# A third slot for the ring of scan states, in the padded input buffer of the convolution

## What was changed

The ring becomes three slots, `ring0`, the first 2048 columns of `padded`, and `ring1`, so state s waits for the sum of state s - 3. States 1, 4, 7, 10 and 13 use `padded`. Its pads are zeroed once more by GpSimd in each turn but the last, after the sum of state 14 is issued (which has waited for the sum of state 13), and ScalarE's copies into `padded` wait for that zeroing. In the last turn the second weight chunk, which goes to `padded`, is loaded after the sum of state 13 has landed, where it was loaded ahead of the turn.

```diff
-            ring = [ring0, ring1]
+
+            ring = [flat(t) for t in (ring0, padded, ring1)]
+            ring[1] = ring[1][:, 0:NI * S]
...
-            pads_zero = sem("pads_zero")
+            pads_zero = signal("pads_zero", 1)
...
                 quant_load(sp, 0, w_blocks[:, 0:CH])
-                sp.wait_ge(*conv_step(B - 1, TAPS - 1))
+                turn(B - 1, 0, False, True)
+                sp.wait_ge(*summed(B - 1, 16 * (NS - 2)))
                 quant_load(sp, 1, w_blocks[:, CH:2 * CH])
-                turn(B - 1, 0, False, True)
...
                         act.wait_ge(*inp_done(b, k + 1))
+                        act.wait_ge(*pads_zero(b, 1))
                         copy(padded[:, 2 * k:2 * k + 2, TAPS - 1:], sc_slot("inp", k)).then_inc(inp_evac.sem, 1)
...
-                    if s >= 2:
-                        dve.wait_ge(*summed(i, 16 * (s - 1)))
-                    V.tensor_tensor(ring[s % 2][:, :, :], du[:, :, :], BC[:, :].unsqueeze(1).broadcast_to([P, NI, S]), ALU.mult)\
+                    if s >= 3:
+                        dve.wait_ge(*summed(i, 16 * (s - 2)))
+                    V.tensor_tensor(by_rows(ring[s % 3]), du[:, :, :], BC[:, :].unsqueeze(1).broadcast_to([P, NI, S]), ALU.mult)\
                         .then_inc(fed.sem, 1)
...
-                    r = ring[s % 2][:, :, :].rearrange("p m l -> p (m l)")
+                    r = ring[s % 3]
...
-                        G.tensor_tensor(ring[s % 2][:, :, :], ring[s % 2][:, :, :],
+                        G.tensor_tensor(by_rows(ring[s % 3]), by_rows(ring[s % 3]),
                                         c_sb[:, s % 2, :].unsqueeze(1).broadcast_to([P, NI, S]), ALU.mult).then_inc(weighed.sem, 1)
...
-                        pool.dma_start(y[:, :, :], ring[s % 2][:, :, :], accum_op=ALU.add).then_inc(summed.sem, 16)
+                        pool.dma_start(flat(y), ring[s % 3], accum_op=ALU.add).then_inc(summed.sem, 16)
+                        if s == NS - 2 and not last_turn:
+                            G.memset(padded[:, :, 0:TAPS - 1], 0.0).then_inc(pads_zero.sem, 1)
```

More of the change, by code:

```diff
@@ L202, in pb, with flat, by_rows @@
                 return mem.enter_context(nc.psum_tensor(name, shape, dt))
+            def flat(t):
+                return t[:, :, :].rearrange("p a b -> p (a b)")
+            def by_rows(t):
+                return t.rearrange("p (m l) -> p m l", m=NI)
             w_in_sb = sb("w_in_sb", [P, ND, 2 * CQ + KR])
@@ L276, in decoder_kernel @@
             BC = pb("BC", [P, S])
-            def flat(t):
-                return t[:, :, :].rearrange("p a b -> p (a b)")
             (quant_load, quant_measure, quant_scale, quant_move, quant_round, quant_code, quant_turn, quant_place,
@@ L1095, in _ @@
                 qr_moved.open(dve)
-                dve.wait_ge(pads_zero, 1)
+                dve.wait_ge(*pads_zero(0, 1))
                 def convolution(i, b):
@@ L1287, in _ @@
                 G.memset(mhalf[:, :], -0.5).then_inc(consts, 1)
-                G.memset(padded[:, :, 0:TAPS - 1], 0.0).then_inc(pads_zero, 1)
+                G.memset(padded[:, :, 0:TAPS - 1], 0.0).then_inc(pads_zero.sem, 1)
                 pool.wait_ge(consts, 1)
```

## The computation

```python
x = jnp.einsum('bld,ed->bel', hidden_states, in_proj_w)
xc = jax.lax.conv_general_dilated(x, conv_w, window_strides=(1,), padding=[(d_conv - 1, 0)],
                                  feature_group_count=d_inner, dimension_numbers=('NCH', 'OIH', 'NCH'))   # d_conv = 4
x = silu(xc + conv_b[None, :, None])
...
def step(state, inp):
    d, b, c, u = inp
    dA = jnp.exp(d[..., None] * A)
    state = state * dA + (d * u)[..., None] * b[:, None, :]
    y = jnp.einsum('bdn,bn->bd', state, c)
    return (state, y)
...
y = y + D[None, :, None] * x
y = y * silu(z)
```

## Where the time went without the edit

| | |
|---|---|
| median of the timed runs | 1380.66 us |
| profiled execution: its own time | 1378.9 us |
| profiled execution: span | 1376.7 us |
| mean granted TensorE clock | 0.901 of full |
| TensorE busy | 1085.9 us (79%) |
| VectorE busy | 1010.9 us (73%) |
| ScalarE busy | 751.7 us (55%) |
| GpSimd busy | 472.6 us (34%) |
| a 1,024 KB weight chunk, issue to landing (median of 4) | 9.9 us |
| y sum DMA, 1,024 KB, issue to landing (median of 64) | 7.0 us |

### One profiled run, no edit

How to read it: one execution, slowest core, us unless ns; L and a number is a source line. 1 busy time by engine, 2 the same in 40 slices (tenths; PEclk the granted TensorE clock), 3 DMA queues, 4 the chain that set the end, 5 groups by cost and what they waited for, 6 DMA issues and landing times. The chain is left out here.

```text
span 1376.7 us, 16764 instructions
## 1 busy us (share of the span) xinstructions
PE 1085.9 (79%) x5490; PEld 580.8 (42%) x5490; DVE 1010.9 (73%) x1134; ACT 751.7 (55%) x1559; POOL 472.6 (34%) x184
## 2 busy tenths in 40 slices
PE   5579878896888789688878976888881268899997
PEld 3235444533444454344544533455431134444443
DVE  3588898567888956798897569888799699634334
ACT  3467767437767763667766457677602143444443
POOL 0034454202444540054544204444466244111010
PEclk9579998998999999789999998999895578999999
DMA  8024544400745441064444404545430510202020
GB/s 295 1 61 100 104 100 96 108 0 20 180 88 108 93 114 28 10 161 100 100 93 92 138 8 120 110 96 107 110 94 0 194 62 0 75 18 91 0 91 30
DMA packets 35248, 116.92 MB, mean 85 GB/s; under 512 B 6352, under 2 KB 7120, under 8 KB 25952
## 3 DMA queue, kind: packets, MB, share of 16 engines
q0 software_dynamic: 9216, 67.11, 24.5%
q1 hardware_dynamic: 25952, 48.80, 10.4%
HBM read 36.21 MB, written 8.39 MB: 32 GB/s over the span
## 5 line engine op out<-in xcount | busy, mean ns | idle before, releaser
L1302 POOL TENSOR_TENSOR ring<-ring,c_sb 128x2048 f32<-128x2048 f32 x64 | 289.7, 4527 | 413.4 <-DVE ring L1082 357.7
L1082 DVE TENSOR_TENSOR_SCAN ring<-dA,ring 128x2048 f32<-128x2048 f32 x64 | 285.2, 4456 | 34.7 <-ACT dA L832 34.7
L559 PE MATMUL SC<-k_sb,queries 128*128 128x512 f32 (+3 forms) x512 | 196.8, 496 | 25.2 <-ACT queries L798 15.8
L832 ACT ACTIVATE dA<-dt,A 128x511 f32<-128x511 f32 x256 | 170.4, 721 | 5.4 <-DVE dA L1163 5.4
L596 PE MATMUL AV<-probsT,v_sb 128*64 128x128 f32 x1280 | 102.4, 290 | 86.5 <-DVE heads_out L1064 79.8
L1074 DVE TENSOR_TENSOR ring<-du,BC 128x2048 f32<-128x2048 f32 x64 | 145.8, 2278 | 32.9 <-DMA y<-ring 31.5
L820 ACT ACTIVATE probs<-SC,nmax 128x128 f32<-128x128 f32 (+3 forms) x256 | 132.2, 525 | 59.2 <-DVE nmax L1051 58.9
L798 ACT ACTIVATE probsT<-TR 128x512 f32<-128x512 f32 (+1 forms) x192 | 101.7, 530 | 92.5 <-PE TR L574 91.5
L1504 DVE SCALAR_TENSOR_TENSOR hlo<-hid,hscale,hhi 128x512 f16<-128x512 f32 x64 | 67.2, 1056 | 85.2 <-ACT hhi L1563 85.2
L559 PEld LDWEIGHTS SC<-k_sb,queries 128*128 128x128 f32 x512 | 92.4, 215 | 80.2 <-issue 50.2
L1051 DVE TENSOR_REDUCE nmax<-SC 128x2 f32<-128x256 f32 (+3 forms) x128 | 104.6, 817 | 25.4 <-PE SC L561 24.5
(11 more groups left out here) (190 smaller groups left out, 1809.8 us busy)
## 6 DMA issues: line engine op xcount, KB each, us to landing
y<-ring POOLq DMA_DIRECT2D x64, 1024.0 KB, 7.0
xn<-in_x SPq DMA_DIRECT2D x5, 1024.0 KB, 5.2
zn<-x_scratch SPq DMA_DIRECT2D x5, 1024.0 KB, 7.3
xs<-in_x SPq DMA_DIRECT2D x4, 1024.0 KB, 10.6
queries<-rot SPq DMA_DIRECT2D x64, 64.0 KB, 2.9
x_scratch<-xs SPq DMA_DIRECT2D x4, 1024.0 KB, 5.1
chunk<-in_w_blocks SPq DMA_DIRECT2D x4, 1024.0 KB, 9.9
xres<-x_scratch SPq DMA_DIRECT2D x4, 1024.0 KB, 6.0
```

Of the source, the lines that this page charges most:

```text
L559: mm(o[:, e, 0:keys], q_sb[:, g % 2, 2 * a + e, qt * P:(qt + 1) * P], k_sb[:, g, 0:keys], start=True, stop=False)
L832: last = nc.scalar.activation(dA[s % 2][:, m, 1:S], dt[:, m, 1:S], ACT.Exp, scale=A[:, m, s:s + 1])
L1082: V.tensor_tensor_scan(r, dA[s % 2][:, :, :].rearrange("p m l -> p (m l)"), r, 0.0, ALU.mult, ALU.add)\
L1302: G.tensor_tensor(ring[s % 2][:, :, :], ring[s % 2][:, :, :], c_sb[:, s % 2, :].unsqueeze(1).broadcast_to([P, NI, S]), ALU.mult).then_inc( ...
```

## On the chip

The kernel now needs 1.5% less time.

The changed kernel takes 1359.89 us (median of 4 runs, 1358.65 to 1360.27), against 1380.6 us before: a ratio of 0.9846, 95% interval 0.9829 to 0.9863. It is 20.7 us faster, or 1.5%. The span of the profiled execution went from 1376.7 to 1358.4 us, which is 18.3 us less (the profiled execution of the kernel before took 1378.9 us, 1.7 us under its median), and the mean granted clock from 0.901 to 0.905.

A forecast was written before the change was run, and what follows sets the result against it. The prediction took VectorE, running back to back in the scan apart from 31.5 us of fill waits on the sum's DMA, as the bound, with TensorE nearly full: 1380.7 - 21 + 1 = 1361 us, range 1351 to 1372.

The forecast's parts named there:

- the third slot lifts it: In the scan, VectorE's fill waits for the sum one state earlier, already landed; nearly all 31.5 us of waits vanish.
- two thirds of the waits count: Of the 31.5 us of fill waits in the scan, two thirds, 21 us, were let count as shortening the kernel.
- the other third: The part of the scan's 31.5 us of waits not counted, as TensorE is nearly full and its scores sometimes come late.
- TensorE is nearly full: In the scan stretches TensorE has little room, and some VectorE stalls are followed by a wait for its scores.
- a stall of VectorE mostly passes on to TensorE: In the scan, TensorE's value product waits for VectorE's head output, 79.8 us in all, so VectorE's stalls mostly reach it.
- The zeroing of the pads: GpSimd zeroes 12 columns per turn after issuing state 14's sum; with some 2.8 us before ScalarE's copy, it should fit.
- The late weight chunk: In the last turn, loaded after state 13's sum, about 9.9 us, landing at 1000.1, 7 us before VectorE reads it.
- give back 1 us for new issues and waits: Across the kernel, 1 us added to the forecast time for the change's new issues and waits.
- The other side: TensorE sets the pace, DMA waits become score waits, late zeroing or chunk adds 3 to 5 us: about 1384; slower 0.03.

## Looking back

### Why the prediction was right, and what it missed

**Right: what bounded the scan, and that the third slot lifts it.** The prediction said that VectorE's fill of a ring slot stood 31.5 us behind the DMA that adds the slot's content of two states earlier to y, and that with three slots that DMA has landed. After the change the fills wait 0.1 us in all. The main cause of the 20.7 us is that this wait went: with the three slots, the zeroing and the moved load kept, and only the fill's wait put back to two states earlier, 31.9 us of waits returned and the kernel took 1380.1 us, 0.9995 of the time before. Cutting the latency instead works as well: with two slots and half of the sum's columns left out, the DMA landed in 4.6 us instead of 7.0, the waits shrank to 0.7 us, and the kernel took 1348.7 us (one of its four runs 1360.9 us). The Trainium skill, "Perfetto Trace Analysis", Optimization Strategy, says that a gap which repeats for a stretch on the engine that should be saturated can mean that SBUF does not hold enough buffers; the trace agrees, with 21 such gaps of up to 3.1 us before and none after.

**Right in size, and partly by luck: two thirds of the waits count, 21 us; 1361 us predicted, 1359.9 us measured.** From first to last fill the four turns became 21.2 us shorter in the profiled executions, and the whole span 18.3 us; the medians differ by 20.7 us. The share of two thirds was a guess, and it came out because most of the loss lay in a few stretches at a lower clock, which the next point shows and the prediction did not foresee. The kernel before ran at 1377.5 to 1391.0 us in 13 further runs, so a hit to within 1.1 us says little about the single terms.

**The reason given for the other third was only half right.** The prediction said that TensorE is nearly full and that some stalls are followed by a wait for its scores. VectorE's wait for scores did rise, from 24.5 to 34.3 us. It also said that a stall of VectorE mostly passes on to TensorE; TensorE's wait for VectorE's head output fell by 10.5 us of the 31.5 us. But the loss was not spread over the scan and its 16 states per turn. In the eight stretches between two fills where the clock was full before and after, 9.8 us of waits gave 9.9 us. The stretch from the fill of state 5 to the fill of state 7 (below, states 5 and 6) had 6.0 us of waits over the four turns, and in the sum they gave nothing (it became 2.2 us shorter in the first two turns and 2.5 us longer in the last two); all other stretches had 25.4 us and gave 21.4 us. In the third and the fourth turn, which had 5.3 us of the 6.0 us, TensorE's granted clock fell there. In the third turn it was 0.92 and 0.93 in these states before, 0.88 and 0.85 after, and the two states grew from 23.3 to 24.2 us although 2.9 us of waits had left them; TensorE's busy time in them grew by 1.0 us for the same number of matmuls.

At a clock of 1.00 the same two states take 21.1 us. Two kernels that left out half of the sum's columns, one with two slots and one with three, showed this in five of their eight turns (and 24.2 to 24.3 us in two, with 0.88 or 0.87 and 0.85). So TensorE does hold the rest back, as the prediction had it, but not because it is nearly full throughout: it does so where a part of the stretch runs at half speed.

With 19.2 us more of VectorE work put where the waits had been, the kernel took 1369.2 us, 9.3 us more. Where the clock was full with and without the addition, 1.20 us of work cost 1.1 us, so VectorE sets the pace there nearly in full. The parts outside states 5 and 6 grew by 15.0 us for 14.4 us of added work, but by 1.6 to 5.3 us in single turns for 3.6 us each. States 5 and 6 got 6 us shorter with 4.8 us more work in them, at a clock that was higher in three of the four turns. That the clock is what changed these lengths follows from the traces; no run set the clock by itself. An even "two thirds" was a good average and a poor mechanism.

**The zeroing of the pads: right.** The prediction said that GpSimd's zeroing of 12 columns fits ahead of ScalarE's copy into the padded buffer, with some 2.8 us for it. It took 0.42 us and ended 2.6 us before that copy.

**The late weight chunk: right that it is in time, too low in its cost.** The prediction checked only whether the chunk lands before VectorE reads it, and it did: it took 5.2 us, where 9.9 us had been allowed. What it left out is what the load does to others. The load now comes at 974.21, beside the loads of two more chunks (974.60 and 977.71) and the sum of state 14 (975.67). That sum took 14.4 us to land, where the same sum took 10.4 us before the change, beside two loads, and 7.1 us is the median of all 64; GpSimd stood 3.86 us until it had, and the stretch from the last fill to GpSimd's first scaling of a chunk grew from 16.3 to 19.5 us. With the last two loads held back until that sum had landed, the sum took 8.3 us, the wait was gone and the stretch was 16.3 us again; the kernel took 1356.9 us, which does not stand clear of the changed kernel's interval. From the last fill to the end of the kernel it was 385.0 us before, 386.7 us after, and 384.8 us with the loads held back. So the step "give back 1 us for new issues and waits" was mis-sized: GpSimd lost 3.2 us to it, and the kernel 1.7 us at its end. Another 1.2 us went ahead of and between the fills of the four turns (the first fill came at 76.48 us, where it was 75.48 us before); no run here shows why. Together they make the 21.2 us won between the fills the 18.3 us of the span. The Trainium skill, "DMA: Bandwidth & Descriptors", Queues, rings and completion order, states that each DMA engine takes turns between the queues that have work, packet by packet; the traces agree in kind, with a sum issued from GpSimd's queue at 14.4 us beside three loads from SyncE's, 10.4 us beside two and 8.3 us beside one.

**The other side did not come.** The strongest rival was that the waits for the DMA only turn into waits for scores, and that the late zeroing or the late chunk adds 3 to 5 us. The late chunk added 1.7 us, and the zeroing held nothing up. The waits for scores rose by 9.8 us, against the 31.5 us that went. With two slots and half of the sum's columns left out, in an execution with the full clock in states 5 and 6 of three turns, waits for scores were only 26.5 us with nearly all of the 31.5 us gone.

### What to carry to other kernels

A gap on the pacing engine behind the DMA that frees a ring slot is removed by one more slot, or by a shorter DMA, and the free room may lie in a buffer that is idle in just that stage; put the old wait back alone to see that it is the wait that counts. When a load is moved later to make such room, ask not only whether it lands in time, but which DMA it will then run beside, and who waits for that one. What a removed wait is worth should be read stretch by stretch with the granted clock beside it: here, at the full clock before and after, 9.8 us of waits were worth 9.9 us, and where the clock fell 5.3 us of them were worth nothing.

### What the runs showed of the hardware

**The same work behind the same gap met different clocks.** TensorE's timeline at the start of state 6 of the third turn, in the changed kernel and then in the kernel that has two slots and leaves out half of the sum's columns:

```profile
630.62 0.44 PE L600 MATMUL AV<-probsT,v_sb 128*64 128x128 f32 x4 [1.81 <-DVE heads_out L1069]
630.99 3.28 PE L549 MATMUL SC<-cqT,nope_sb 128*96 128x512 f32 x4
```

```profile
621.48 0.44 PE L596 MATMUL AV<-probsT,v_sb 128*64 128x128 f32 x4 [1.81 <-DVE heads_out L1064]
621.85 1.96 PE L545 MATMUL SC<-cqT,nope_sb 128*96 128x512 f32 x4
```

Both follow a gap of 1.81 us, yet the four products took 3.28 us in one and 1.96 us in the other; most of the first ran at the lower of the two clock levels (1.2 GHz where the full one is 2.4 GHz; all of it at that level would be twice 1.96 us, 3.92 us). Within one kernel, too, the turns differed. The times of that two-slot kernel differ likewise: three at 1348.2 to 1349.1 us with a mean granted clock of 0.910 to 0.912, and one at 1360.9 us with 0.901. What decides which stretch runs at the lower level was not settled here. The gap just before does not tell the turns apart. The DMA load does not either: with more VectorE work in the changed kernel, states 5 and 6 of the fourth turn ran at 1.00 while 103 and 112 GB/s were moved, and with three slots and half of the sum they ran at 0.87 and 0.85 with 63 and 46 GB/s. A shift in time of the whole kernel was not tried.

**A tiny VectorE instruction that took 3.90 us.** In the changed kernel, VectorE's last step of the second chunk's factors, beside GpSimd's scaling of the first chunk (from 991.21, for 3.94 us):

```profile
990.73 0.55 DVE L121 RECIPROCAL rot<-rot 128x64 f32<-128x64 f32 x1
991.32 3.90 DVE L123 TENSOR_SCALAR rot<-rot 128x64 f32<-128x64 f32 x1
```

The same instruction took 0.20 us for the first chunk, at 987.74. Here it ends at 995.22, and GpSimd's product at 995.15. The Trainium skill, "SBUF — State Buffer", SBUF: two separate sides, says that VectorE in its two-port modes and GpSimd share a pair of ports under an exclusive lock, so that the later one stands until the earlier one's instruction is over; the trace agrees, within 0.1 us, though it does not show in which mode VectorE ran. Before the change another of these small steps ran beside that scaling, from 1010.17 for 1.79 us; it ended at 1011.96, and GpSimd's product at 1011.90.
